# Three small GpSimd loads moved behind batch 0's key stacks, masks made later, and the list of steps laid anew in a two-layer cross-attention kernel

## What was changed

GpSimd issued the loads of the side column, the boxes and the image tokens right after its first memset. Now they are a step `small` of the list, behind `0.ks.0.3`. VectorE's `0.masks` stands behind `0.pv.0.0`; it stood behind `0.tpT.0`. The whole list is laid anew: on GpSimd all four `0.ks.0.j` stand ahead of `0.weight.5` (two stood behind it), on SyncE `0.wq.1` stands behind `0.ks.1.0` (it stood ahead of all `0.ks.1.j`), and the key stacks of the other batches go out in another order of parts. The steps themselves and their semaphores are the same.

```diff
 ORDER = """
-0.qs.0.0 0.ctx.0.0 0.ctx.0.1 0.weight.0 0.ctx.0.2 0.warm.0 0.kt.0 0.weight.1 0.gram.0 0.qs.0.1 0.weight.2 0.k.0.0 0.q.0 0.weight.3 0.k.0.1 0.k.0.2
-0.weight.4 0.v.0.0 0.tp.0 0.tpn.0 0.v.0.1 0.ks.0.0 0.tpT.0 0.masks.0 0.begin.v.0.2 0.ks.0.1 0.weight.5 0.begin.v.0.3 0.sem.0 0.max.0.0 0.v.0.2
-0.max.0.1 0.max.0.8 0.qs.0.2 0.v.0.3 0.max.0.9 0.max.0.2 0.begin.k.1.0 0.max.0.3 0.max.0.10 0.max.0.11 0.begin.k.1.1 0.max.0.4 0.max.0.5 0.k.1.0
-0.semT.0 0.max.0.6 0.max.0.7 0.qs.0.3 0.max.0.16 0.k.1.1 0.begin.v.1.1 0.mT.0.0 0.max.0.17 0.max.0.18 0.begin.v.1.0 0.ks.0.2 0.max.0.19 0.max.0.12
-0.v.1.0 0.max.0.13 0.ones.0 0.ks.0.3 0.v.1.1 0.exp.0.0.0 0.load.0 0.max.0.14 0.exp.0.0.1 0.exp.0.0.2 0.max.0.15 1.next 0.residual.0 0.v.1.2
-0.exp.0.1.0 0.exp.0.1.1 0.aux.1 0.pv.0.0 0.mT.0.1 0.exp.0.1.2 0.exp.0.2.0 0.ipk.1 0.exp.0.2.1 0.aux.0 0.exp.0.2.2 0.pv.0.1 0.exp.0.3.0 0.exp.0.3.1
-0.exp.0.3.2 0.pv.0.2 0.load.1 0.wq.1 0.exp.0.4.0 0.wo.0 0.exp.0.4.1 0.exp.0.4.2 1.ctx.0.0 0.pv.0.3 0.mask.1 0.kip 0.ipkT.1 0.pv.0.4 1.ctx.0.1 0.ks.1.3
...
+0.ctx.0.0 0.warm.0 0.ks.0.0 0.ctx.0.1 0.weight.0 0.ks.0.1 0.ctx.0.2 0.weight.1 0.ks.0.2 0.qs.0.0 0.kt.0 0.gram.0 0.weight.2 0.k.0.0 0.q.0 0.weight.3
+0.qs.0.1 0.k.0.1 0.k.0.2 0.v.0.0 0.tp.0 0.v.0.1 0.tpT.0 0.tpn.0 0.weight.4 0.qs.0.2 0.begin.v.0.2 0.qs.0.3 0.v.0.2 0.sem.0 0.ks.0.3 0.max.0.0
+0.max.0.1 0.begin.v.0.3 0.v.0.3 0.max.0.8 0.max.0.9 0.semT.0 0.small.0 0.max.0.2 0.begin.k.1.1 0.max.0.3 0.max.0.10 0.begin.k.1.0 0.aux.1 0.max.0.11
+0.max.0.4 0.weight.5 0.max.0.5 0.k.1.0 0.begin.v.1.0 0.max.0.6 0.max.0.7 0.max.0.16 0.k.1.1 0.mT.0.0 0.max.0.17 0.load.0 1.next 0.begin.v.1.1
+0.max.0.18 0.max.0.19 0.max.0.12 0.v.1.0 0.max.0.13 0.v.1.1 0.ones.0 0.exp.0.0.0 0.max.0.14 0.exp.0.0.1 0.exp.0.0.2 0.max.0.15 0.v.1.2 0.exp.0.1.0
+0.exp.0.1.1 0.pv.0.0 0.masks.0 0.mT.0.1 0.exp.0.1.2 0.exp.0.2.0 0.wo.0 0.ipk.1 0.aux.0 0.exp.0.2.1 0.load.1 0.exp.0.2.2 0.pv.0.1 0.ks.1.0 0.exp.0.3.0
+0.exp.0.3.1 0.exp.0.3.2 0.pv.0.2 0.exp.0.4.0 0.exp.0.4.1 0.exp.0.4.2 0.pv.0.3 0.wq.1 0.mask.1 0.ipkT.1 1.ctx.0.0 0.residual.0 0.pv.0.4 1.ctx.0.1
+0.oT.0.0 0.ks.1.1 0.ks.1.2 0.oT.0.1 0.ks.1.3 0.kip 1.kt.0 0.oT.0.2 0.extra 0.ipv.1 1.ctx.0.2 0.hsT.0 1.v.0.0 0.out.0 0.masked 1.q.0 0.qs.1.3 0.xT.1
...
@@
-    NO_BANK = ("begin", "pv", "store", "residual", "tpn", "ctx", "weight", "warm", "ip", "ones", "masks", "wo", "wq", "load",
+    NO_BANK = ("begin", "pv", "store", "residual", "tpn", "ctx", "weight", "warm", "ip", "ones", "masks", "wo", "wq", "load", "small",
                "next", "aux", "qs", "ks", "masked", "extra", "kip")
@@
             pool.dma_start(aux_in, c_aux).then_inc(aux_loaded, 16)
             nc.gpsimd.memset(f32(q_st[0][AUX:ROW_M, :, :]), 0.0).then_inc(q_aux_zeroed, 1)
-            pool.dma_start(side_col[:, :], side.rearrange("(s a) -> s a", a=1)).then_inc(side_loaded, 16)
-            pool.dma_start(box[:, :, :], boxes.rearrange("b m e -> (b m) e").partition_broadcast(S)).then_inc(box_loaded, 16)
-            pool.dma_start(ip_in[:, :, :], ipT).then_inc(ip_loaded, 16)
+            def load_small():
+                pool.dma_start(side_col[:, :], side.rearrange("(s a) -> s a", a=1)).then_inc(side_loaded, 16)
+                pool.dma_start(box[:, :, :], boxes.rearrange("b m e -> (b m) e").partition_broadcast(S)).then_inc(box_loaded, 16)
+                pool.dma_start(ip_in[:, :, :], ipT).then_inc(ip_loaded, 16)
 
             def step_of_pool(b, step):
...
+                if step[0] == "small":
+                    load_small()
                 if step[0] == "aux":
```

More of the change, by code:

```diff
@@ L58 @@
-0.v.1.0 0.max.0.13 0.ones.0 0.ks.0.3 0.v.1.1 0.exp.0.0.0 0.load.0 0.max.0.14 0.exp.0.0.1 0.exp.0.0.2 0.max.0.15 1.next 0.residual.0 0.v.1.2
-0.exp.0.1.0 0.exp.0.1.1 0.aux.1 0.pv.0.0 0.mT.0.1 0.exp.0.1.2 0.exp.0.2.0 0.ipk.1 0.exp.0.2.1 0.aux.0 0.exp.0.2.2 0.pv.0.1 0.exp.0.3.0 0.exp.0.3.1
-0.exp.0.3.2 0.pv.0.2 0.load.1 0.wq.1 0.exp.0.4.0 0.wo.0 0.exp.0.4.1 0.exp.0.4.2 1.ctx.0.0 0.pv.0.3 0.mask.1 0.kip 0.ipkT.1 0.pv.0.4 1.ctx.0.1 0.ks.1.3
-0.oT.0.0 0.oT.0.1 1.kt.0 0.oT.0.2 1.ctx.0.2 0.ipv.1 0.hsT.0 0.ks.1.2 1.v.0.0 0.out.0 1.q.0 0.xT.1 0.qs.1.3 1.k.0.0 0.q.1 0.masked 1.k.0.1 1.k.0.2
@@ new lines @@
+0.exp.0.1.1 0.pv.0.0 0.masks.0 0.mT.0.1 0.exp.0.1.2 0.exp.0.2.0 0.wo.0 0.ipk.1 0.aux.0 0.exp.0.2.1 0.load.1 0.exp.0.2.2 0.pv.0.1 0.ks.1.0 0.exp.0.3.0
+0.exp.0.3.1 0.exp.0.3.2 0.pv.0.2 0.exp.0.4.0 0.exp.0.4.1 0.exp.0.4.2 0.pv.0.3 0.wq.1 0.mask.1 0.ipkT.1 1.ctx.0.0 0.residual.0 0.pv.0.4 1.ctx.0.1
+0.oT.0.0 0.ks.1.1 0.ks.1.2 0.oT.0.1 0.ks.1.3 0.kip 1.kt.0 0.oT.0.2 0.extra 0.ipv.1 1.ctx.0.2 0.hsT.0 1.v.0.0 0.out.0 0.masked 1.q.0 0.qs.1.3 0.xT.1
+1.k.0.0 0.q.1 1.k.0.1 1.k.0.2 1.v.0.1 1.tp.0 0.qs.1.1 0.max.1.0 0.max.1.8 1.ks.0.2 1.tpn.0 1.begin.v.0.2 1.gram.0 0.max.1.2 1.qs.0.0 0.max.1.10
@@ new lines @@
+1.v.0.2 1.tpT.0 1.qs.0.1 0.max.1.4 1.begin.v.0.3 0.max.1.6 0.qs.1.0 1.v.0.3 0.max.1.16 1.sem.0 0.qs.1.2 0.max.1.18 0.mT.1.0 1.begin.k.1.0 0.max.1.12
+0.max.1.14 1.k.1.0 1.qs.0.3 1.begin.k.1.1 0.mT.1.1 1.max.0.0 0.exp.1.0.0 1.qs.0.2 1.max.0.1 1.k.1.1 0.exp.1.0.1 1.max.0.8 1.max.0.9 1.max.0.2
+0.exp.1.0.2 0.exp.1.1.0 0.exp.1.1.1 0.exp.1.1.2 1.max.0.3 0.pv.1.0 1.max.0.10 1.max.0.11 0.exp.1.2.0 0.exp.1.2.1 1.max.0.4 0.exp.1.2.2 1.max.0.5
+0.pv.1.1 1.max.0.6 1.max.0.7 0.exp.1.3.0 1.max.0.16 0.pv.1.2 1.mT.0.0 1.max.0.17 0.exp.1.3.1 1.ks.1.3 0.exp.1.3.2 1.max.0.18 1.max.0.19 1.semT.0
@@ new lines @@
+1.max.0.12 0.exp.1.4.0 1.ks.0.3 0.exp.1.4.1 1.max.0.13 0.exp.1.4.2 1.max.0.14 0.pv.1.3 1.max.0.15 1.exp.0.0.0 1.exp.0.0.1 0.pv.1.4 1.extra 1.mT.0.1
+0.oT.1.0 1.exp.0.0.2 1.ks.1.1 1.exp.0.1.0 1.exp.0.1.1 1.v.1.0 1.exp.0.1.2 2.next 0.oT.1.1 1.ks.0.0 0.oT.1.2 1.exp.0.2.0 1.exp.0.2.1 1.exp.0.2.2
+1.ks.0.1 1.kip 1.ks.1.2 1.pv.0.0 1.pv.0.1 0.hsT.1 1.masked 2.qs.0.3 1.exp.0.3.0 1.begin.v.1.1 1.exp.0.3.1 1.exp.0.3.2 1.v.1.1 1.exp.0.4.0 1.exp.0.4.1
+1.exp.0.4.2 0.store.1 0.out.1 1.pv.0.2 1.ks.1.0 2.qs.0.0 1.pv.0.3 1.pv.0.4 1.residual.0 1.oT.0.0 1.qs.1.0 1.oT.0.1 1.oT.0.2 2.q.0 1.hsT.0 1.v.1.2
@@ new lines @@
+1.qs.1.1 2.ctx.0.0 2.ctx.0.1 1.out.0 2.ctx.0.2 2.kt.0 1.xT.1 2.k.0.0 1.q.1 2.k.0.1 2.k.0.2 2.v.0.0 2.tp.0 1.qs.1.3 1.max.1.0 1.max.1.8 2.gram.0
+2.tpn.0 1.max.1.2 1.max.1.10 2.tpT.0 2.begin.v.0.1 1.max.1.4 2.sem.0 1.max.1.6 2.v.0.1 1.max.1.16 2.begin.v.0.2 1.max.1.18 2.v.0.2 1.qs.1.2 1.max.1.12
+1.mT.1.0 2.ks.0.0 1.max.1.14 2.qs.0.1 2.begin.k.1.1 2.begin.k.1.0 1.mT.1.1 2.max.0.0 2.max.0.1 2.k.1.0 2.max.0.8 2.k.1.1 2.semT.0 1.exp.1.0.0
+2.max.0.9 2.max.0.2 2.max.0.3 2.begin.v.0.3 1.exp.1.0.1 2.v.0.3 2.max.0.10 2.qs.0.2 2.max.0.11 1.exp.1.0.2 1.exp.1.1.0 2.max.0.4 1.exp.1.1.1 2.max.0.5
@@ new lines @@
+1.pv.1.0 1.exp.1.1.2 1.exp.1.2.0 2.max.0.6 1.exp.1.2.1 2.max.0.7 2.max.0.16 1.exp.1.2.2 1.pv.1.1 2.mT.0.0 2.max.0.17 1.exp.1.3.0 1.exp.1.3.1
+2.max.0.18 1.exp.1.3.2 2.max.0.19 2.max.0.12 1.exp.1.4.0 1.pv.1.2 2.max.0.13 1.exp.1.4.1 2.max.0.14 1.exp.1.4.2 2.max.0.15 1.pv.1.3 1.pv.1.4 2.mT.0.1
+2.exp.0.0.0 1.oT.1.0 2.exp.0.0.1 1.oT.1.1 2.exp.0.0.2 2.exp.0.1.0 2.ks.1.2 1.oT.1.2 2.v.1.0 3.next 2.begin.v.1.1 2.exp.0.1.1 2.exp.0.1.2 2.exp.0.2.0
+2.ks.0.3 2.pv.0.0 2.ks.1.1 2.exp.0.2.1 2.exp.0.2.2 2.v.1.1 2.extra 2.ks.1.3 2.ks.0.1 1.hsT.1 2.exp.0.3.0 2.exp.0.3.1 2.exp.0.3.2 3.qs.0.0 2.ks.0.2
@@ new lines @@
+2.kip 2.pv.0.1 2.pv.0.2 2.exp.0.4.0 2.exp.0.4.1 2.exp.0.4.2 1.out.1 3.qs.0.1 2.pv.0.3 1.store.1 2.pv.0.4 2.oT.0.0 2.residual.0 2.oT.0.1 2.masked
+2.v.1.2 2.oT.0.2 3.ctx.0.0 3.ctx.0.1 3.q.0 2.hsT.0 3.kt.0 2.qs.1.1 2.out.0 3.ctx.0.2 2.fill.1.313 2.xT.1 2.fill.2.304 2.ks.1.0 2.q.1 3.k.0.0 3.k.0.1
+3.k.0.2 2.max.1.0 2.max.1.8 3.gram.0 2.max.1.2 2.max.1.10 3.tp.0 2.max.1.4 2.max.1.6 2.qs.1.0 3.qs.0.3 3.residual.0 3.v.0.0 3.tpn.0 2.max.1.16
+2.max.1.18 3.tpT.0 2.qs.1.3 3.begin.v.0.1 2.max.1.12 3.sem.0 2.qs.1.2 3.qs.0.2 2.max.1.14 3.v.0.1 2.mT.1.0 2.mT.1.1 3.max.0.0 3.semT.0 3.max.0.1
@@ new lines @@
+3.max.0.8 3.begin.k.1.0 3.max.0.9 3.max.0.2 3.max.0.3 3.k.1.0 3.max.0.10 3.max.0.11 3.max.0.4 3.begin.k.1.1 3.max.0.5 3.begin.v.0.2 3.max.0.6
+3.max.0.7 3.k.1.1 3.ks.0.0 3.max.0.16 3.max.0.17 3.ks.0.1 3.mT.0.0 3.v.0.2 3.begin.v.0.3 3.max.0.18 3.max.0.19 3.max.0.12 3.v.0.3 3.exp.0.0.0
+3.max.0.13 3.max.0.14 3.exp.0.0.1 3.max.0.15 3.exp.0.0.2 2.fill.10.90 3.mT.0.1 3.exp.0.1.0 3.exp.0.1.1 3.ks.0.3 3.exp.0.1.2 3.pv.0.0 3.exp.0.2.0
+3.ks.1.2 3.exp.0.2.1 3.exp.0.2.2 3.pv.0.1 3.exp.0.3.0 3.exp.0.3.1 3.ks.0.2 3.exp.0.3.2 3.ks.1.0 3.pv.0.2 3.exp.0.4.0 3.kip 3.ks.1.1 3.exp.0.4.1
@@ new lines @@
+3.exp.0.4.2 3.extra 3.pv.0.3 2.fill.1.303 3.pv.0.4 3.oT.0.0 3.oT.0.1 3.oT.0.2 2.fill.1.305 2.exp.1.0.0 3.masked 3.begin.v.1.0 3.hsT.0 2.exp.1.0.1
+2.exp.1.0.2 3.out.0 2.exp.1.1.0 3.xT.1 2.exp.1.1.1 2.exp.1.1.2 3.q.1 2.exp.1.2.0 2.exp.1.2.1 3.v.1.0 3.begin.v.1.1 2.exp.1.2.2 3.v.1.1 3.qs.1.0
+3.v.1.2 3.qs.1.3 2.pv.1.0 3.ks.1.3 3.max.1.0 3.max.1.8 2.pv.1.1 3.max.1.2 2.exp.1.3.0 3.max.1.10 2.exp.1.3.1 2.exp.1.3.2 3.max.1.4 2.exp.1.4.0
+3.max.1.6 2.exp.1.4.1 2.exp.1.4.2 3.qs.1.2 3.max.1.16 2.pv.1.2 3.max.1.18 3.mT.1.0 2.pv.1.3 3.max.1.12 3.max.1.14 2.pv.1.4 2.oT.1.0 3.exp.1.0.0
@@ L94 @@
```

(3 more changed lines are left out.)

## The computation

```python
# layer 0: 77 text tokens, 298 image tokens
q = x @ Wq
text_out = softmax(q_h @ k_text_h * scale) @ v_text_h
sem      = softmax(q @ k_text * scale) @ text @ ip.T * scale          # one row for all heads
ip_out   = softmax(q_h @ k_ip_h * scale + 0.5 * sem) * spatial_mask @ v_ip_h
x1 = (text_out + ip_out) @ Wout + bout + x
# layer 1: 367 text tokens, the last 8 are image tokens
q = x1 @ w_q
out_text = softmax(q_h @ k_h * scale) @ v_h
out_ip   = softmax(q_h @ k_ip_h * scale + mask_from_boxes) @ v_ip_h
out = (out_text + out_ip) @ w_out + b_out + x1
```

## Where the time went without the edit

| | |
|---|---|
| time, median of 3 runs (lowest to highest) | 288.08 us (287.7 to 289.01) |
| the profiled execution: its own time | 289.23 us |
| its span, slowest core (range of the 8 cores) | 287.4 us (283.9 to 287.4) |
| granted TensorE clock, every core | 1.00 |
| busy: PE / PEld / DVE / ACT / POOL | 277.2 / 243.4 / 185.2 / 134.6 / 54.6 us |
| share of the chain that ended last: PE / ACT / DVE / DMA | 88% / 5% / 3% / 2% |
| longest DMA of the list: Wq, 576 KB each, issue to landing | 8.9 us |

### One profiled run, no edit

One profiled execution on the slowest core, in us unless ns is written; L12 is line 12 of the kernel. 1 busy time (PEld: TensorE's weight loads), 2 busy tenths in 40 slices (PEclk: granted clock), 3 DMA queues, 4 the chain that ended last, 5 costly groups with the idle time before them and its releaser, 6 DMA issues.

```text
span 287.4 us, 7259 instructions; the slowest of 8 cores (283.9 to 287.4 us)
## 1 busy us (share of the span) xinstructions
PE 277.2 (96%) x2850; PEld 243.4 (85%) x2850; DVE 185.2 (64%) x572; ACT 134.6 (47%) x306; POOL 54.6 (19%) x105
## 2 busy tenths in 40 slices
PE   7999999999999989899999999999999999899997
PEld 4798997669999879799999889898888988787875
DVE  3659598660558888644397879562598886019733
ACT  2365326753321866834322777652121376355650
POOL 1804910000283000000490000002470001040000
DMA  6987656476564325214572015514680003651001
GB/s 156 294 304 178 152 60 232 141 253 142 127 163 117 97 82 110 61 43 115 128 163 64 21 24 128 174 39 116 152 196 9 2 3 66 141 130 33 5 5 40
DMA packets 21764, 32.10 MB, mean 112 GB/s; under 512 B 5564, under 2 KB 17306, under 8 KB 21723
## 3 DMA queue, kind: packets, MB, share of 16 engines
q1 hardware_dynamic: 17154, 22.66, 29.2%
q0 software_dynamic: 3552, 7.83, 12.3%
q10 hardware_dynamic: 1024, 1.15, 1.4%
HBM read 11.93 MB, written 0.57 MB: 44 GB/s over the span
## 4 chain that ended last, share of the span: by engine, by line
PE 88%; ACT 5%; DVE 3%; DMA 2%; issue 1%; SPq 1%; DVEq 0%; ACTq 0%
PE ring_banks L1005 46%; PE outputs_pair L1156 10%; PE ring_banks L1133 9%; PE ring_banks L1117 9%; PE ring_banks L1015 6%; PE ring_banks L1201 4%; ACT prob L602 3%; DVE row_max L791 2%; PE ring_banks L1264 2%; PE outputs_pair L1117 2%; DMA q_st<-max_rows 2%; DVE prob L808 1%; ACT rowT L548 1%; SPq L400 1%; PE ring_banks L1246 1%
## 5 line engine op out<-in xcount | busy, mean ns | idle before, releaser
L1133 PE MATMUL ring_banks<-q_st,k_st 103*125 103x224 f32 x240 | 41.4, 287 | 1.3 <-DMA q_st<-max_rows 1.3
L1005 PE MATMUL ring_banks<-w_hi,ctx_hi 128*125 128x320 f32 (+1 forms) x128 | 41.6, 325 | 0.7 <-ACT val L573 0.4
L808 DVE TENSOR_TENSOR prob<-ring_banks,semT 125x448 f32<-125x448 f32 x60 | 34.5, 618 | 8.6 <-PE ring_banks L1133 8.3
L1005 PE MATMUL ring_banks<-w_lo,ctx_hi 128*125 128x320 f32 (+1 forms) x128 | 39.6, 309 | 0.0
L1005 PE MATMUL ring_banks<-w_hi,ctx_lo 128*125 128x320 f32 (+1 forms) x128 | 39.6, 309 | 0.0
L1117 PE MATMUL ring_banks<-k_st,q_st 96*112 96x376 f32 (+1 forms) x130 | 37.4, 356 | 1.4 <-issue 1.3
L1133 PEld LDWEIGHTS ring_banks<-q_st,k_st 103*125 103x125 f32 x240 | 33.8, 188 | 5.7 <-issue 2.7
L602 ACT ACTIVATE prob<-prob 125x448 f32<-125x448 f32 x60 | 32.7, 577 | 12.0 <-DVE prob L808 11.7
L1156 PE MATMUL outputs_pair<-prob,val 125*17 125x112 f32 x1280 | 37.2, 260 | 0.9 <-ACT prob L602 0.5
L796 DVE CUSTOM_DVE_ANT_0 ring_banks<-ring_banks,sem_f 112x298 f32<-112x298 f32 x80 | 37.2, 466 | 0.0
L1156 PEld LDWEIGHTS outputs_pair<-prob,val 125*17 125x17 f32 x1280 | 28.6, 97 | 6.9 <-ACT prob L602 2.8
(11 more groups left out here) (141 smaller groups left out, 472.1 us busy)
## 6 DMA issues: line engine op xcount, KB each, us to landing
ctx_in<-in_ctxT_dram SPq DMA_DIRECT2D x4, 752.0 KB, 5.8
k_st<-k_hi POOLq DMA_DIRECT2D x16, 141.0 KB, 2.9
k_st<-k_hi SPq DMA_DIRECT2D x16, 141.0 KB, 2.6
q_st<-q_hi SPq DMA_DIRECT2D x24, 84.0 KB, 2.3
k_st<-k_hi POOLq DMA_DIRECT2D x16, 94.0 KB, 2.1
k_st<-k_hi SPq DMA_DIRECT2D x16, 94.0 KB, 2.5
q_st<-q_hi SPq DMA_DIRECT2D x24, 56.0 KB, 2.1
wq<-in_Wq_dram SPq DMA_DIRECT2D x2, 576.0 KB, 8.9
```

Source lines behind the costliest of these rows:

```text
L808: nc.vector.tensor_tensor(prob[0:CT, n % 3, c * GROUP_W:(c + 1) * GROUP_W].rearrange("p (h s) -> p h s", h=4), bank(b, "exp", 0, g, c)[0:C ...
L1005: last = nc.tensor.matmul(dst, *terms[t], start=(t == 0), stop=(t == n - 1))
L1133: last = nc.tensor.matmul(t[0:CT, r * PAIR_W:r * PAIR_W + PAIR_W], k_st[place][0:K_EXP, p, c * CT:c * CT + CT], q_st[place][0:K_EXP, p, :] ...
```

## Timing with the edit

The kernel now needs 0.75% more time.

| | before | after |
|---|---|---|
| median (lowest to highest) | 288.02 us (287.64 to 289.01), 7 runs | 290.18 us (289.26 to 291.57), 7 runs |
| ratio, 95% interval | | 1.0075 [1.005, 1.010] |
| profiled execution: its own time / span of the slowest core | 289.23 / 287.4 us | 291.13 / 289.3 us |
| spans of the 8 cores | 283.9 to 287.4 us | 284.6 to 289.3 us |
| busy: PE / DVE / ACT / POOL | 277.2 / 185.2 / 134.6 / 54.6 us | 277.4 / 185.4 / 135.1 / 55.2 us |

What follows compares the result with a forecast made beforehand. The prediction took TensorE to bound the kernel. From 288.1 us it took 0.3 for the early part and 0.8 for the new list, giving 287.0 us, with 284.2 to 289.6 us as the range.

Steps and rivals of the forecast that it cites:

- TensorE bounds the kernel, and only its idle time can be won: Whole kernel: TensorE is busy 277.2 of 287.4 us; winnable are 10.2 us idle and some waiting hidden inside modelled matmuls.
- GpSimd's four key stacks of batch 0 end at 32.2 us and its half of the splitting of weight 5 at 37.7, and TensorE waits for neither: Start, GpSimd: key stacks end some 3.7 us earlier, weight 5's halves 5 us later; TensorE waits for neither.
- The early part brings 0 to 0.5 us: Start of the kernel: moving three small loads and relieving VectorE of masks before the first maxima gains 0 to 0.5 us.
- A better interleave takes back 0.8 us in batches 1 to 3: Batches 1 to 3: the new list wins 0.8 us of roughly 8 us idle time outside start and tail.
- The strongest way to the other side: Layer 1's Wq, issued behind a waiting key stack, lands 4 us later than 70.4 us; TensorE stands about 2 us: 290.0 us.

## Review

### Why the prediction was wrong

It forecast 287.0 us, a gain of 1.1, with 284.2 to 289.6 us as the range; measured were 290.18 us against 288.02, a loss of 2.2 us (ratio 1.0075, interval 1.005 to 1.010).

**The main cause.** A batch's queries are brought into place in four query stacks, each by three DMAs, and TensorE's product for the maximum of a head reads one of them. In the new list SyncE sends batch 1's query stack 3 ahead of a pair of row-max DMAs and stack 2 behind them, while TensorE needs stack 2 (head 4) before stack 3 (head 6). The last DMA of stack 2 was issued at 95.79 us and landed 3.6 us later, and TensorE stood at head 4 for 1.36 us on the mean of the cores, between 1.0 and 1.7 on all eight. On two of the eight the clock was then halved for 3.4 us, another 1.7 us for that core, and the metric is the slowest core; runs without a halved clock had 289.9 us all the same, so most of the loss is not the clock's. With only these two stacks exchanged in the new kernel, the stand was 0.00 us and the ratio fell from 1.0075 to 1.0014 [0.999, 1.0038]: 0.61 of the 0.75%, about 1.8 us, and the mean span of the cores fell from 286.8 to 285.5 us. Put into the kernel before, the same exchange the wrong way round made it slower by a ratio of 1.0035 [1.0015, 1.0056].

**TensorE bounds the kernel, and only its idle time can be won.** Right, and it should have been read the other way too. TensorE was 96% busy, so there was little to win and much that could be delayed. On the slowest core of before the last of these stacks was already waited for, 0.79 us at head 6. The forecast used idle time as a stock to be won and did not ask which waits a new order can lengthen.

**GpSimd's four key stacks of batch 0 end at 32.2 us and its half of the splitting of weight 5 at 37.7, and TensorE waits for neither.** Right in mechanism. On the slowest core the stacks ended at 30.74 us and weight 5 at 36.38, each about 1.4 us ahead of the forecast because the first keys were there 1.7 us earlier on that core, and no wait for either shows.

**The early part brings 0 to 0.5 us, from the three small loads being out of the way and VectorE being relieved of the masks.** Wrong in size and in cause. The new kernel leads by 0.9 us at the first keys. There a stand of 0.61 us is gone: in the old list ScalarE's copies of weight 1 came after its copy of the text keys, in the new one before. The chain of before has that copy (`att`), the copy of the weight (`w_hi`) and VectorE's low part (`w_lo`), one behind the other, ahead of the first keys:

```profile
13.63 0.42 ACT att L544
14.06 0.64 ACT w_hi L531
14.72 0.84 DVE w_lo L713
15.69 1.89 PE ring_banks L1005 x12
```

It is the list. The small loads and masks moved alone, in the kernel before, leave the first keys where they were (15.25 against 15.27 us) and make the first scores later by 0.5 us; in all they gave a ratio of 1.0018 [0.9995, 1.004].

**A better interleave takes back 0.8 us in batches 1 to 3.** This is the step that failed. It was a number without a row; the idle time outside start and tail that it drew on was put at roughly 8 us, and is 6.9 (10.2 less 1.5 before the first matmul and 1.9 from 270 us on). From 80 us on the list lost 1.9 us against before (from 0.9 ahead to 1.0 behind on the mean of the cores). Beside the main cause, batch 3's query stack 1 stands behind stack 3 on GpSimd's queue though head 2 needs it first: 0.81 us at that head. With this exchanged as well, the kernel came to a ratio of 0.9985 [0.9964, 1.0006], 0.3% below the exchange in batch 1 alone; the two intervals overlap, but the trace has the stand gone and 0.65 us gained. So the new list without its two misplaced stacks is level with the old one, at best 0.4% ahead.

**The strongest way to the other side is that Wq of layer 1, issued behind a key stack, lands late: 290.0 us.** The time is near the measured one by luck, the cause is not. Its product started at 70.28 us on the slowest core with no wait ahead of it.

What stays open: why one core's stand halves the clock and another's of nearly the same length does not (1.56 and 1.53 us of idle time on the two cores with a halved clock, 1.41 us on one without), and the 0.14% that the exchange of batch 1's two stacks leaves, which its interval does not tell from nothing. A halt inside a `pv` group (values times probabilities) of batch 2 at 184 us was not looked into: 1.2 us on the slowest core of the kernel after and 0.4 us on two others, 0.6 us on one core of before. The small stand of 0.42 us ahead of a head maximum of batch 0 at 83 us was not tried by a run either.

The Trainium skill, "TensorE: Matmul & The Clock Gate", section "HAM oscillation — how this bites in real kernels", tells of a kernel in which TensorE waits for a DMA between bursts of matmuls and its clock falls for the burst behind. By kind this case's traces agree, with a granted clock of 0.66 in the 5 us behind a stand of 1.56 us; the waits that the page shows are longer, about 3 to 5 us. The Trainium skill, "DMA: Bandwidth & Descriptors", section "Anatomy of one DMA — SWDGE (gpsimd) path", puts most of the fixed time of about 2 us of a DMA that GpSimd issues to its completion. The 56 KB DMAs here, issued by SyncE, took 2.0 to 3.6 us from issue to landing, and no run here splits that time.

### What to carry to other kernels

When a list or schedule is changed, go queue by queue: write down the order in which each DMA queue sends the parts and the order in which the bottleneck engine first reads them; a part that is needed earlier and sent later is late by what lies ahead of it in the queue, less the slack that it had. Here the last DMA of the misplaced stack was issued 3.5 us behind that of the stack sent first, and TensorE stood 1.4 us. Look in the old trace for the part that only just arrives: at that place the schedule has no slack. On several cores add a second price to a stand of the bottleneck, a clock that is halved on some of them, because the slowest core sets the time.

### What the runs showed of the hardware

The granted clock fell to 1.2 GHz behind short stands: 1.56 us on one core, with TensorE busy for 3.44 of the 5 us around it, and 1.53 us on a second core. It fell 0.6 and 1.7 us after the stand had ended. A third core, with a stand of 1.41 us and busy for 3.44 of the same 5 us too, kept the full clock. On both cores the clock stayed low for 3.4 us, as it did behind the 2.4 us stand of the kernel before with the small loads and the masks moved. Such a core appeared in 9 of 18 runs of the two kernels with the misplaced stack, in 5 of 22 runs of the new kernel with the stacks put in order, and in 1 of 34 runs of the kernel before.

A wait for a DMA can be shown as "issue": the 1.56 us ahead of the head that read the misplaced stack had no releaser in the chain, while the DMA view put the landing at 99.39 us, 0.09 us ahead of the matmul. Where "issue" is longer than a fraction of a microsecond, the landing times of the tile that is read are the place to look.
